# First loads of a 1-core fused kernel: one weight load asked for ahead of one x load, two x loads issued by ScalarE

**Trace summary.** One profiled execution on the slowest core, in us unless ns is written; L12 is line 12 of the kernel. 1 busy time (PEld: TensorE's weight loads), 2 busy tenths in 40 slices (PEclk: granted clock), 3 DMA queues, 4 the chain that ended last, 5 costly groups with the idle time before them and its releaser, 6 DMA issues.

```text
span 969.0 us, 13700 instructions
## 1 busy us (share of the span) xinstructions
PE 963.2 (99%) x5470; PEld 795.8 (82%) x5470; DVE 796.2 (82%) x639; ACT 403.1 (42%) x372; POOL 31.8 (3%) x63
## 2 busy tenths in 40 slices
PE   9999999999999999999999999999999999999998
PEld 7888888888888888888888888888888888888886
DVE  4897877998867897788787888789987769887987
ACT  5553553443344333332356444544333443323221
POOL 3400000000000000000010000000000000000001
PEclk9999999999999999999999999999999999999999
DMA  9031044025013101240541211521340140022013
GB/s 332 29 128 69 1 173 174 20 78 185 25 44 131 44 1 66 80 181 0 202 148 44 87 44 48 214 87 31 117 157 1 44 142 33 1 71 82 1 44 130
DMA packets 23918, 84.50 MB, mean 87 GB/s; under 512 B 2786, under 2 KB 6898, under 8 KB 18098
## 3 DMA queue, kind: packets, MB, share of 16 engines
q1 hardware_dynamic: 21600, 76.03, 21.6%
q0 software_dynamic: 2112, 7.36, 2.0%
q10 hardware_dynamic: 146, 0.26, 0.1%
HBM read 75.25 MB, written 8.39 MB: 86 GB/s over the span
## 4 chain that ended last, share of the span: by engine, by line
PE 98%; DMA 1%; SPq 0%; ACT 0%; DVE 0%; issue 0%
PE banks L729 32%; PE banks L731 31%; PE banks L730 31%; PE banks L873 1%; PE banks L836 1%; DMA st<-x_pairs_in 1%; PE banks L794 1%; PE banks L817 1%; SPq L612 0%; PE banks L862 0%; PE banks L897 0%; ACT r L1035 0%; DVE r L1248 0%; SPq L536 0%; SPq L613 0%
## 5 line engine op out<-in xcount | busy, mean ns | idle before, releaser
L729 PE MATMUL banks<-s_hi,t_hi 128*128 128x512 f32 x1344 | 525.6, 391 | 0.3 <-ACT r L1035 0.3
L730 PE MATMUL banks<-s_lo,t_hi 128*128 128x512 f32 x1344 | 523.2, 389 | 0.0
L731 PE MATMUL banks<-s_hi,t_lo 128*128 128x512 f32 x1344 | 523.0, 389 | 0.0
L729 PEld LDWEIGHTS banks<-s_hi,t_hi 128*128 128x128 f32 x1344 | 252.2, 188 | 54.3 <-issue 1.6
L731 PEld LDWEIGHTS banks<-s_hi,t_lo 128*128 128x128 f32 x1344 | 252.3, 188 | 52.9
L730 PEld LDWEIGHTS banks<-s_lo,t_hi 128*128 128x128 f32 x1344 | 252.3, 188 | 51.8
L1115 DVE TENSOR_TENSOR t_lo<-w,t_hi 128x1024 fp32r<-128x1024 f32 x134 | 159.7, 1218 | 9.5 <-ACT t_hi L1004 9.5
L1243 DVE TENSOR_TENSOR r<-banks,r 128x1024 f32<-128x1024 f32 x102 | 123.5, 1220 | 45.9 <-PE banks L731 42.9
L1004 ACT CAST t_hi<-w 128x1024 fp32r<-128x1024 f32 x134 | 136.3, 1049 | 48.5 <-PE banks L731 38.8
L972 ACT CAST s_hi<-st 128x2048 fp32r<-128x2048 f32 x40 | 76.6, 1914 | 169.1 <-PE banks L731 121.2
L972 ACT CAST s_hi<-r 128x2048 fp32r<-128x2048 f32 (+1 forms) x35 | 61.6, 1767 | 169.4 <-PE banks L731 169.4
(11 more groups left out here) (90 smaller groups left out, 374.9 us busy)
## 6 DMA issues: line engine op xcount, KB each, us to landing
w<-w_up_in SPq DMA_DIRECT2D x15, 1024.0 KB, 4.9
w<-w_base_in SPq DMA_DIRECT2D x10, 1024.0 KB, 4.8
w<-w_down_in SPq DMA_DIRECT2D x8, 1024.0 KB, 5.3
r<-x_t_in SPq DMA_DIRECT2D x8, 1024.0 KB, 6.6
w<-w_lin_in SPq DMA_DIRECT2D x8, 1024.0 KB, 5.2
out_t<-r POOLq DMA_DIRECT2D x14, 512.0 KB, 3.3
we<-w_expin_in SPq DMA_DIRECT2D x10, 512.0 KB, 4.5
w<-w_expup_in SPq DMA_DIRECT2D x4, 1024.0 KB, 4.7
```

The source lines that it names most:

```text
L729: pe.matmul(out, w_hi, x_hi, start=start, stop=False, skip_group_check=True)
L730: pe.matmul(out, w_hi, x_lo, start=False, stop=False, skip_group_check=True)
L731: return pe.matmul(out, w_lo, x_hi, start=False, stop=stop, skip_group_check=True)
```

**Old kernel.**

- time, median of 3 runs: 971.03 us (970.98 to 971.45)
- the profiled execution's own time: 970.72 us
- its span in the trace: 969.0 us
- PE busy: 963.2 us (99%)
- DVE busy: 796.2 us (82%)
- ACT busy: 403.1 us (42%)
- PE's share of the chain that ended last: 98%

**Task.**

```python
def reference(x, itok, cond_weights, w12, b12, w3, b3, W, lora_A, lora_B, W_org, lora_down, lora_up, keys, Wq):
    # x: (32, 64, 1024) f32; itok: (32,) ints below 16
    mixed = einsum('bct,bcd->bdt', x, cond_weights[itok])      # 64x64 mixing of each sample
    x12 = einsum('bsk,mk->bsm', mixed, w12) + b12              # 1024 -> 2048
    x1, x2 = split(x12, 2, axis=-1)
    x = x + einsum('bsm,nm->bsn', silu(x1) * x2, w3) + b3      # 1024 -> 1024
    y = einsum('bsi,io->bso', x, W) + lora(x, lora_A[itok], lora_B[itok])
    coeffs = softmax((y.mean(axis=1) @ Wq.T) @ keys.T / sqrt(128))
    h = einsum('bsi,eir->bser', y, lora_down)
    return x + einsum('bsi,oi->bso', y, W_org) + einsum('be,bser,ero->bso', coeffs, h, lora_up)
```

**Change tried.** On the queue of SyncE, the first half of the first weight block is asked for ahead of the first half of the fourth pair of x (c = 3) instead of behind it. The second feature halves of pairs 0 and 1 leave the queue of SyncE. ScalarE issues them, after it has waited for its own load of the first half of pair 0, and ahead of all its other work. Data, computation and all later loads stay.

```diff
             for c in range(1, 4):
+                if c == 3:
+                    sp.dma_start(w_half(0, 0), w_up0[0][:, 0:8 * P]).then_inc(w_first_loaded, 16)
                 sp.dma_start(x_pair(0, c)[:, 0:4 * P], x_pairs[c][:, 0:4 * P]).then_inc(x_loaded[c], 16)
-            sp.dma_start(w_half(0, 0), w_up0[0][:, 0:8 * P]).then_inc(w_first_loaded, 16)
-            for c in range(4):
+            for c in range(2, 4):
                 sp.dma_start(x_pair(0, c)[:, 4 * P:], x_pairs[c][:, 4 * P:]).then_inc(x_rest_loaded[c], 16)
             sp.dma_start(w_half(0, 1), w_up0[0][:, 8 * P:]).then_inc(w_loaded[0], 16)
...
         def scalar_engine(act):
             act.dma_start(idx_sb[:, :], idx).then_inc(idx_loaded, 16)
             act.dma_start(x_pair(0, 0)[:, 0:4 * P], x_pairs[0][:, 0:4 * P]).then_inc(x_loaded[0], 16)
+            act.wait_ge(x_loaded[0], 16)
+            for c in range(2):
+                act.dma_start(x_pair(0, c)[:, 4 * P:], x_pairs[c][:, 4 * P:]).then_inc(x_rest_loaded[c], 16)
```

**Outcome.** Run time stayed within half a per cent, up by 0.32%.

| | before | after |
|---|---|---|
| time, median of 9 runs | 970.81 us (969.94 to 971.45) | 974.24 us (972.28 to 974.70) |
| the profiled execution's own time, its span | 970.72 us, 969.0 us | 974.53 us, 972.8 us |
| mean granted clock of the profiled span | 1.000 | 0.998 |

The ratio is 1.0032 with a 95% interval of 1.0024 to 1.0041: the kernel became slower by 3.4 us (974.24 - 970.81).

A forecast was written before the change was run, and what follows sets the result against it. The first 14 us, where TensorE's and ScalarE's chains meet at product 0, were taken to set the end, with TensorE busy afterwards. TensorE's mixing ending near 13.1 instead of 13.53 gave 0.4 us less: 970.6 us, range 970.0 to 971.7.

The forecast's parts named there:

- the 4.5 us: Start, ScalarE's queue: second halves issued about 5.9 us take 4.5 us like its pair 0 load, landing near 10.4, not 10.8.
- TensorE's own chain: Start of product 0: pair 0's second half lands, then mixing of 1.16 and 1.56 us; end moves from 13.53 to near 13.1.
- The end moves with the start: After the first 14 us TensorE is busy throughout, so the start's gain or loss moves the end by the same amount.
- The weight half came earlier: SyncE's queue: no longer behind 256 KB of pair 3, 0.79 us; cast starts about 9.3, first s_lo ready about 12.6.
- two chains met there: Start of product 0, near 13.5 us: TensorE's mixing and ScalarE's cast through VectorE's s_lo meet; both must shorten for a gain.
- ScalarE's table load: ScalarE's start: the 1.28 us load may fall behind its wait, to about 6.8, delaying its first copy but not the cast.
- The other side: ScalarE's two transfers share DMA engines with SyncE's backlog, take 7.2 us, land at 13.1; 973.4 us; chance of slower 0.03.
- the priced 2.4 us: Start of the kernel: how much later it would be if ScalarE's two transfers took 7.2 us as before.

**Why the prediction was wrong.**

The prediction was 970.6 us with a range of 970.0 to 971.7 us, and no change beyond 0.2% with a chance of 0.95. The time was 974.24 us against 970.81 us, slower by 0.32% (0.24% to 0.41%).

**The main cause** is that ScalarE asks for the second feature halves of pairs 0 and 1 only after its wait for pair 0, at 5.5 and 5.9 us. By then SyncE had asked for nine loads, 3.1 MB (cond_sb, the first halves of pairs 1 to 3, the second halves of pairs 2 and 3, both 512 KB halves of the first weight block, and the 512 KB of pair 4 at 5.02 us), and the DMA engines moved 0.3 to 0.4 MB a microsecond. No packet of ScalarE's two loads moved until after 9.0 us, when SyncE's queue had moved about 1.8 MB of its own, and they landed by 12.43 and 14.34 us. TensorE, which takes the pairs in a fixed order, stood still for 1.42 and 0.80 us. Four runs show it. With ScalarE's issue alone the kernel took 974.97 us (ratio 1.0035), and with SyncE's new order alone 970.62 us (ratio 0.9991). With the two loads asked for as late, but by SyncE, it took 975.46 us (ratio 1.0044). With ScalarE asking at once, at 1.8 us, it took 971.23 us (ratio 1.0010). So the loss comes with the late asking and not with ScalarE's queue: early on either queue cost 0.1% or nothing, late on either cost more than 0.3%.

**What failed: the 4.5 us.** The prediction said that TensorE's own chain would shorten by 0.4 us, since the second half of pair 0, issued about 5.9 us, would take the 4.5 us that ScalarE's first load had taken, and land near 10.4 us. It was issued a little sooner, at 5.45 us, and took 6.98 us (12.43 - 5.45). The 4.5 us had been measured on a load issued at 1.4 us, when only 256 KB of another load had been asked for. The same profile had a better row: a load of the same size, issued by SyncE at 3.53 us, took 7.24 us, behind 1.6 MB that SyncE had asked for ahead of it. A time to landing belongs to its moment, not to its queue.

**Pair 3 was left out of TensorE's chain.** The prediction noted that the first half of pair 3 comes later by 512 KB, but took it to matter for ScalarE's copy only. TensorE needs it ahead of pair 0's second half. In the kernel before TensorE had finished the first halves at 10.14 us; in the kernel after it waited 1.27 us for pair 3 and finished at 11.01 us, later than the 10.81 us at which it had started on pair 0's second half before. So even a landing at 10.4 us would have shortened nothing. With SyncE's order alone TensorE came to pair 3 at 10.02 us and to the second halves of pairs 1 to 3 at 12.03 us, before at 11.97 us.

**The second load was left out.** The prediction followed pair 0 only. Pair 1's second half was issued 0.4 us after it and took 8.49 us, and the chain went through it. The matmuls on pair 0 bridged 1.16 us of that; the rest was idle time.

**The clock was left out.** After idle stretches of 1.27, 1.42 and 0.80 us the granted clock was 0.50 from 14.8 to 18.0 us, and the second halves of pairs 1 to 3 took 2.72 us instead of 1.56 us. With extra matmuls in the idle stretches the data came as late, the clock was 1.00 there, the group took 1.63 us and the kernel 973.24 us: 1.0 us less in the median, 1.3 us less in the span of the profiled run. In the kernel before, 6 of 39 runs beside the experiments had a mean clock of 0.998 and took 972.3 to 972.7 us; of 9 runs of the changed kernel, 7 had 0.998. So with the late loads an occasional loss of the clock became the usual one.

**What held.** The end moves with the start: the mixing of pairs 4 and 5 began 3.89 us later and the span grew by 3.8 us. The weight half came earlier: the cast started at 9.12 us (forecast 9.3) and the first s_lo at 12.31 us, 0.46 us sooner than before. But two chains met there, as the prediction said, and the one that got longer decided: with SyncE's order alone TensorE's chain was what it had been (12.03 against 11.97 us), and the kernel took 970.62 us, a ratio of 0.9991 (0.9982 to 1.0001). ScalarE's table load did fall behind its wait, at 6.54 us, and cost nothing, as its copies ended at 8.90 us, before the weight half came.

**The other side, as named.** The prediction priced it at 973.4 us, with 7.2 us to landing (2.4 us late), and gave "slower" a chance of 0.03. The time to landing was nearly right (6.98 us for pair 0's second half), but from an issue at 5.45 and not 5.9 us: TensorE started on it 1.62 us later than before (12.43 against 10.81 us). That the mixing of pairs 1 to 3 began 2.41 us later is near the priced 2.4 us by luck, as the wait for pair 1, which was not in that sum, made up the difference; the clock added the rest of the loss. Its mechanism was half right. The backlog of SyncE's queue is what costs: no packet moved for 3.5 us. Sharing costs too: from 10 to 13 us the two queues moved 227 and 242 packets, but 0.42 and 0.84 MB, and with SyncE holding back its second weight half and all behind it, pair 1's second half landed at 12.57 us instead of 14.34 us.

The Trainium skill, "DMA: Bandwidth & Descriptors", section "Rules for kernel authors", says that spreading DMAs over issuing engines brings no bandwidth, since they all run on the same 16 engines, and only saves issue time. The runs here agree: the early issue by ScalarE was no faster than the early issue by SyncE (971.23 and 970.62 us, each beside before at 970.55 and 970.90 us).

**What stays open.** Why ScalarE's loads moved nothing for 3.5 us although the engines were serving SyncE's queue all that time (495 packets from 5.5 to 9.0 us), while from 10 us both queues moved packets in nearly equal number, is not settled. With the second weight half and all behind it held back, ScalarE's first packet still moved only at about 9 us, so those loads are not the reason. That SyncE's same late loads landed at 13.71 us shows only that going around its queue was no disadvantage.

**What to carry to other kernels.**

A load that is moved to another engine's queue can still be served after most of what was asked for before it, as here: pair 0's second half landed at 12.43 us, when SyncE's queue, with 3.1 MB asked for ahead of it, had moved more than 2.6 MB. So ask for it at the point in time that its consumer's order needs, and do not put a wait ahead of the issue. Estimate its landing from a load issued beside the same backlog, not from the first load of the kernel. When a load moves back in the order, look for every engine that reads it, not for one. Where TensorE's order is fixed, add to each new idle stretch at the start what the clock may cost behind it.

**What the runs showed of the hardware that was not expected.**

- A load on a second queue started late: issued at 5.45 us, it moved its first packet after 9.0 us, with SyncE's queue served without a break. A load issued on the same queue at 1.4 us had landed by about 5.4 us (1.41 + 4.02).
- From 10 to 13 us, with loads of both queues under way, the queues shared by packets and not by bytes: 227 to 242 packets, 0.42 to 0.84 MB.
- Idle stretches of 1.27, 1.42 and 0.80 us, with work of 1.1 to 1.2 us between them, were followed by 3.2 us at half the clock. With SyncE's next loads held back, stretches of 0.68 and 0.59 us were not. With ScalarE asking at once, stretches of 0.41 and 1.26 us were not either in the profiled run. With ScalarE's issue alone, a single stretch of 3.09 us was.
